# Selective scan on eight cores: last states copied by ScalarE four pairs at once, input weighed on VectorE, B for VectorE's products in PSUM

### What is the reference?

```python
delta = softplus(dts + dt_bias)                       # (K=4, d=256, L=4096)
def step(h, inp):                                     # h: (K, 256, 16)
    d_t, x_t, B_t, C_t = inp
    dA = exp(d_t[..., None] * As)
    h = dA * h + (d_t * x_t)[..., None] * B_t[:, :, None, :]
    y = einsum('bkdn,bkn->bkd', h, C_t)
    return h, y
_, ys = lax.scan(step, h0, (d_l, x_l, B_l, C_l))
# directions: row by row, column by column, and both reversed
```

### Which lines change?

Last states: VectorE's copy of each pair's last column is gone. The state buffers have one more column; the scan writes columns 1 to 512, GpSimd's C product writes columns 0 to 511, so that the last state stays in column 512, and ScalarE copies it for four pairs in one instruction. Reversed directions are now read in reversed order at their source, and all scans run forward. Input: u = delta*x moves from GpSimd (one 128x1024 product) to VectorE (two of 128x512, from PSUM), the sum delta is copied out of PSUM by ScalarE, and one step of the softplus is dropped. B: TensorE spreads B of VectorE's pairs over the partitions in PSUM (`ps_p`), only GpSimd's pairs load it by DMA, into one buffer. The pairs of GpSimd's inflow are 0, 2, 4, 6, 8 in place of 2, 4, 6, 10, 14; VectorE has 10, 12 and 14. The state ring has 8 slots in place of 7.

```diff
-POOL_N = (2, 4, 6, 10, 14)
+POOL_N = (0, 2, 4, 6, 8)
 DVE_PAIRS = HALF - len(POOL_N)
 POOL_LEAD = 2
 NEXT = 8
-HR = 7
+HR = 8
+SAVED = 4
+ROW_BUFS = 2
 RING = 4
 LAG = 3
 PUT = 3
 LEAD = 1
+LOG_SLACK = 2.0 ** -21
...
-        b_rep = p.sb("b_rep", [P, 2, CH])
-        h = [p.sb(f"h{s}", [P, 2, CH]) for s in range(HR)]
-        state = p.sb("state", [P, 2, PAIRS])
+        b_rep = p.sb("b_rep", [P, CH])
+        states = p.sb("h", [P, HR, 2, 1 + CH])
+        h = [states[:, s, :, 1:1 + CH] for s in range(HR)]
+        hc = [states[:, s, :, 0:CH] for s in range(HR)]
+        state = p.sb("state", [P, PAIRS, 2])
...
-            c = c if k < 2 else CB - 1 - c
-            part = slice(c * ROWS, (c + 1) * ROWS)
+            part, along = slice(c * ROWS, (c + 1) * ROWS), slice(None)
+            if k >= 2:
+                first = N // WW - 1 - c * ROWS
+                part, along = slice(first, first - ROWS if first >= ROWS else None, -1), slice(None, None, -1)
             if half is not None:
-                return some[:, half, part, :] if k % 2 == 0 else some[:, half, :, part].rearrange("p h w -> p w h")
-            return some[:, :, part, :] if k % 2 == 0 else some[:, :, :, part].rearrange("p f h w -> p f w h")
+                return some[:, half, part, along] if k % 2 == 0 else some[:, half, along, part].rearrange("p h w -> p w h")
+            return some[:, :, part, along] if k % 2 == 0 else some[:, :, along, part].rearrange("p f h w -> p f w h")
...
                 eng.wait_ge(y_summed, 2 * (x - HR) + 2)
+                eng.wait_ge(state_saved, (x - HR) // SAVED + 1)
             eng.wait_ge(u_loaded[q], 16 * QN * (t + 1))
-            eng.wait_ge(b_loaded[hf], 16 * (t + 1))
-            return eng.tensor_tensor(h[x % HR][:, :, :], u_rep[:, q], halves(b_rep[:, hf, :], 2), ALU.mult)
+            if n in POOL_N:
+                eng.wait_ge(b_loaded, 16 * (2 * t + hf + 1))
+                weight = b_rep[:, :]
+            else:
+                eng.wait_ge(b_spread, t + 1)
+                weight = ps_p[:, :]
+            return eng.tensor_tensor(h[x % HR], u_rep[:, q], halves(weight, 2), ALU.mult)
...
+                def spread_b(t):
+
+                    last = 2 * min(t + 2, T)
+                    pe.wait_ge(u_ready, last)
+                    pe.wait_ge(delta_ready, last)
+                    pe.wait_ge(spread_ready, 1)
+                    pe.matmul(ps_p[:, :], spread,
+                              rows[t % ROW_BUFS][0:2 * NS, :], start=True, stop=True).then_inc(b_spread, 1)
...
                 def prepare(n, t):
                     if n == 3 and t + 1 < T:
                         expand_dt(t + 1, 1)
-                    if n == 8 and t + 2 < T:
+                    if n == 8:
+                        spread_b(t)
+                    if n == 14 and t + 2 < T:
                         expand_dt(t + 2, 0)
                     if n in (9, 11) and t + 1 < T:
                         turn_u(t + 1, (9, 11).index(n))
-                    if n == 13 and t + 3 < T:
-                        project(t + 3)
-                    if n == 15 and t + 3 < T:
-                        turn_b(t + 3)
+                    if n == 12 and t + 2 < T:
+                        project(t + 2)
+                    if n == 14 and t + 2 < T:
+                        turn_b(t + 2)
...
-                        pe.matmul(ps_y[part * DB:(part + 1) * DB, f, :], cm("sum4"), h[x % HR][:, f, :],
+                        pe.matmul(ps_y[part * DB:(part + 1) * DB, f, :], cm("sum4"), hc[x % HR][:, f, :],
...
+                def copy_delta(t, half):
+
+                    act.wait_ge(u_ready, 2 * t + half + 1)
+                    act.activation(delta[:, half, :], ps_p[:, :], ACT.Copy).then_inc(delta_ready, 1)
+
+                def save(x):
+
+                    n = x % PAIRS
+                    act.wait_ge(scanned, 2 * (x + SAVED))
+                    act.activation(state[:, n:n + SAVED, :], states[:, x % HR:x % HR + SAVED, :, CH],
+                                   ACT.Copy).then_inc(state_saved, 1)
...
                 def prepare(n, t):
-                    if n == 0 and 0 < t < T - 2:
-                        copy_b(t + 2)
+                    if n == 0 and t + 1 < T:
+                        log_dt(t + 1, 0)
                     if n == 1 and t + 1 < T:
-                        log_dt(t + 1, 0)
                         square_dt(t + 1, 0)
+                    if n == 3 and t + 1 < T:
+                        copy_delta(t + 1, 0)
                     if n == 4 and t + 1 < T:
                         relu_dt(t + 1, 1)
                         abs_dt(t + 1, 1)
                         log_dt(t + 1, 1)
                     if n == 6 and t + 1 < T:
                         square_dt(t + 1, 1)
-                    if n == 9 and t + 2 < T:
+                    if n == 8 and t + 1 < T:
+                        copy_delta(t + 1, 1)
+                    if n == 13 and t + 2 < T:
+                        copy_rows(t + 2)
+                    if n == 14 and t + 2 < T:
+                        copy_b(t + 2)
+                    if n == 15 and t + 2 < T:
                         relu_dt(t + 2, 0)
                         abs_dt(t + 2, 0)
-                    if n == 11 and t + 2 < T:
                         exp_dt(t + 2, 0)
-                    if n == 14 and t + 3 < T:
-                        copy_rows(t + 3)
...
+                        if n % SAVED == 1 and x >= SAVED + 1:
+                            save(x - SAVED - 1)
...
+                dve.tensor_copy(spread.rearrange("p (n c) -> p n c", c=DB),
+                                inside(identity[0:2 * NS, KINDS * QN:(KINDS + 1) * QN], DB)).then_inc(spread_ready, 1)
...
-                def small_or_log(t, half):
+                def near_zero(t, half):
+
+                    v = 2 * t + half
+                    dve.wait_ge(sq_ready, v + 1)
+                    dve.scalar_tensor_tensor(ps_p[:, :], poly[:, half, :], 13.0 / 16.0, ps_p[:, :],
+                                             ALU.add, ALU.mult).then_inc(near_ready, 1)
+
+                def log_or_near(t, half):
 
                     v = 2 * t + half
                     dve.wait_ge(ln_ready, v + 1)
-                    dve.wait_ge(sq_ready, v + 1)
-                    dve.scalar_tensor_tensor(delta[:, half, :], ps_p[:, :], 0.02, delta[:, half, :],
-                                             ALU.is_lt, ALU.add).then_inc(far_ready, 1)
-                    dve.scalar_tensor_tensor(ps_p[:, :], poly[:, half, :], 13.0 / 16.0, ps_p[:, :],
-                                             ALU.add, ALU.mult).then_inc(near_ready, 1)
-
-                def join_delta(t, half):
+                    dve.wait_ge(near_ready, v + 1)
+                    dve.scalar_tensor_tensor(ps_p[:, :], delta[:, half, :], LOG_SLACK, ps_p[:, :],
+                                             ALU.add, ALU.min).then_inc(log_ready, 1)
+
+                def add_relu(t, half):
 
                     v = 2 * t + half
-                    dve.wait_ge(far_ready, v + 1)
-                    dve.wait_ge(near_ready, v + 1)
-                    dve.tensor_tensor(ps_p[:, :], ps_p[:, :], delta[:, half, :], ALU.min).then_inc(log_ready, 1)
                     dve.wait_ge(log_ready, v + 1)
-                    dve.tensor_tensor(delta[:, half, :], ps_p[:, :], relu[:, half, :], ALU.add).then_inc(delta_ready, 1)
-
-                def save(x):
-
-                    n = x % PAIRS
-                    last = CH - 1 if x // PAIRS // CB < 2 else 0
-                    dve.wait_ge(scanned, 2 * x + 2)
-                    dve.tensor_copy(state[:, :, n:n + 1], h[x % HR][:, :, last:last + 1]).then_inc(state_saved, 1)
-
-                def prepare(n, t):
+                    dve.tensor_tensor(ps_p[:, :], ps_p[:, :], relu[:, :], ALU.add).then_inc(sum_ready, 1)
+
+                def weigh(t, half):
+
+                    dve.wait_ge(sum_ready, 2 * t + half + 1)
+                    lines = [some.rearrange("p (a b) -> p a b", b=WW) for some in (u[:, half, :], ps_p[:, :])]
+                    dve.tensor_tensor(lines[0], lines[1], piece(xc, t, half), ALU.mult).then_inc(u_ready, 1)
+
+                def prepare(n, t, f):
                     if n in (2, 6) and t + 1 < T:
-                        small_or_log(t + 1, (2, 6).index(n))
-                        join_delta(t + 1, (2, 6).index(n))
+                        (near_zero, log_or_near)[f](t + 1, (2, 6).index(n))
+                    if n in (3, 7) and t + 1 < T:
+                        (add_relu, weigh)[f](t + 1, (3, 7).index(n))
...
                 def scan(t, n):
 
                     x = t * PAIRS + n
-                    order = slice(None) if t // CB < 2 else slice(None, None, -1)
                     if not is_turned(n):
                         wait_direct(dve, t, n)
+                    elif x >= HR:
+                        dve.wait_ge(state_saved, (x - HR) // SAVED + 1)
                     for f in range(2):
```

(120 more changed lines are left out.)

9 lines of the change are left out of this document (3 added, 6 removed).

### What did one profiled run look like?

One profiled execution on the slowest core, in us unless ns is written; L12 is line 12 of the kernel. 1 busy time (PEld: TensorE's weight loads), 2 busy tenths in 40 slices (PEclk: granted clock), 3 DMA queues, 4 the chain that ended last, 5 costly groups with the idle time before them and its releaser, 6 DMA issues. The chain is left out here.

```text
span 3741.4 us, 40096 instructions; the slowest of 8 cores (3664.7 to 3741.4 us)
## 1 busy us (share of the span) xinstructions
PE 2768.9 (74%) x12271; PEld 1505.6 (40%) x12271; DVE 2982.6 (80%) x3581; ACT 2414.7 (65%) x3781; POOL 1717.6 (46%) x745
## 2 busy tenths in 40 slices
PE   5667676766666666667666667879999999987776
PEld 2222222222222222222222222538989899873323
DVE  7768989888888888888888866667888787857884
ACT  2266666666666666666666643537777777737994
POOL 3168888888888888888888860000000000000001
PEclk8777878777877777777777777788898898977998
DMA  4053434342525352534343410005576656640000
GB/s 161 32 117 75 114 73 115 70 114 70 117 71 114 75 114 75 113 75 110 79 104 85 100 45 9 1 25 91 90 106 89 98 95 99 95 57 6 1 1 6
DMA packets 160726, 288.46 MB, mean 77 GB/s; under 512 B 23128, under 2 KB 98264, under 8 KB 158688
## 3 DMA queue, kind: packets, MB, share of 16 engines
q1 hardware_dynamic: 160512, 285.90, 36.8%
HBM read 140.58 MB, written 11.01 MB: 41 GB/s over the span
## 5 line engine op out<-in xcount | busy, mean ns | idle before, releaser
L1046 POOL TENSOR_TENSOR h<-h,c_rep 128x1024 f32<-128x1024 f32 x512 | 1207.1, 2358 | 366.6 <-DVE state L976 366.6
L2555 POOL TENSOR_TENSOR gpart<-glate 128x256 f32<-128x256 f32 x8 | 5.8, 724 | 1503.0 <-ACT glate L2510 1502.4
L1008 DVE TENSOR_TENSOR_SCAN h<-ps_da,state,h 128x512 f32<-128x512 f32 x448 | 567.9, 1268 | 138.2 <-issue 103.9
L713 PE MATMUL ps_inflow<-common_sb,ub_tok 128*128 128x128 f32 x2048 | 407.2, 342 | 334.9 <-DVE h L1008 328.8
L1008 DVE TENSOR_TENSOR_SCAN h<-da_sb,state,ps_inflow 128x512 f32<-128x512 f32 x448 | 563.3, 1266 | 80.6 <-ACT ps_da L919 71.7
L730 PE MATMUL ps_y<-h,common_sb 128*32 128x512 f32 x2048 | 588.5, 752 | 47.7 <-POOL h L1046 47.7
L713 PEld LDWEIGHTS ps_inflow<-common_sb,ub_tok 128*128 128x128 f32 x2048 | 279.4, 172 | 675.0 <-DVE h L1008 382.0
L919 ACT ACTIVATE da_sb<-d_rep,neg_a 128x512 f32<-128x512 f32 x512 | 355.4, 716 | 300.2 <-DVE h L1008 298.0
L875 ACT ACTIVATE ub_tok<-u_rows,b_tok 128x256 f32<-128x256 f32 x1024 | 451.5, 495 | 3.6
L1994 ACT ACTIVATE v_hi<-s_ps_v 128x512 fp32r<-128x512 f32 x512 | 305.8, 599 | 186.2 <-PE s_ps_v L1930 177.6
L919 ACT ACTIVATE ps_da<-d_rep,neg_a 128x512 f32<-128x512 f32 x512 | 340.9, 684 | 107.6 <-DVE h L1008 105.4
(11 more groups left out here) (355 smaller groups left out, 4718.6 us busy)
## 6 DMA issues: line engine op xcount, KB each, us to landing
d_rep<-delta SPq DMA_DIRECT2D x512, 128.0 KB, 3.8
xt<-poly SPq DMA_DIRECT2D x512, 128.0 KB, 3.6
phi_in<-phi_table SPq DMA_DIRECT2D x256, 256.0 KB, 5.0
c_rep<-staged_bc SPq DMA_DIRECT2D x128, 256.0 KB
b_rep<-staged_bc SPq DMA_DIRECT2D x64, 256.0 KB
xt<-in_x_cm_dram SPq DMA_DIRECT2D x8, 512.0 KB, 8.2
m_plus<-in_m_plus_dram SPq DMA_DIRECT2D x4, 1024.0 KB, 6.0
m_minus<-in_m_minus_dram SPq DMA_DIRECT2D x4, 1024.0 KB, 9.2
```

The costliest lines, as they stand in the source:

```text
L713: mm = pe.transpose(ps_r[f][:, i * P:(i + 1) * P], ub[hf][:, i, f * QUADS + q, :], identity)
L1008: dve.tensor_tensor_scan(h[x % HR][:, f, order], da[v % RING][:, order], inflow, start, ALU.mult, ALU.add).then_inc(scanned, 1)
L1046: pool.tensor_tensor(h[x % HR][:, :, :], h[x % HR][:, :, :], halves(c_rep[:, g, :], 2), ALU.mult).then_inc(hc_ready, 1)
```

### What were the times without the change?

| | |
|---|---|
| time, median of 3 runs | 3699.75 us |
| span of the profiled execution (slowest core) | 3741.4 us |
| the other cores | 3664.7 to 3738.0 us |
| scan instructions on the profiled core, first to last start | 207.0 to 2211.7 us |
| stretch 1000 to 1800 us of it: busy VectorE / GpSimd / ScalarE / TensorE | 700.2 / 657.6 / 544.1 / 532.9 us |
| 400 to 1800 us: idle of GpSimd before its C products, ended by VectorE's state copy | 249.3 us |

### Faster or slower?

Faster: a run takes 5.2% less time than it did.

The changed kernel takes 3502.75 us, the kernel before 3694.88 us (medians of 5 runs each); the ratio is 0.9476, with a 95% interval of 0.9452 to 0.95. That is 192 us less. Forecast were 3475 us, in a range of 3390 to 3590.

A forecast was written before the change was run, and what follows sets the result against it. GpSimd, coupled with VectorE, was taken as the floor: 52 us for a tile plus some 3 us of chain waits gave 55 to 56 us, 7 us less in 32 tiles, about 225 us. Predicted 3475 us, range 3390 to 3590.

The forecast's parts named there:

- forecast of about 225 us less: Scan stage: 55 to 56 us for a tile, 7 us less in each of 32 tiles; later stages unchanged.
- The copies were counted as 5 us: VectorE: removing 16 state copies in a tile, 6.4 us with some under the scans, saves about 5 us.
- B in PSUM was counted as 2 us of a tile: VectorE's three B products: 1.4 us each with B in PSUM, instead of 2.07; 2 us less for a tile.
- GpSimd was taken for the new floor: GpSimd, 49.5 us of instructions, coupled with VectorE: 30.7 us issuing, about 19 us VectorE, 2.4 us C product; 52 us.
- Busy time was forecast at 48 us: VectorE in a tile: near 48 us left without state copies and with shorter B products, from 54.9 us busy.
- strongest risk: ScalarE and TensorE, finishing one chain through one PSUM buffer, stall both partners 10 us a tile: 63 us, 3720 in total.
- The 3 us that the forecast itself added for this chain: ScalarE's waits in the chain through one PSUM buffer were to add some 3 us for a tile.
- this sum, 55 to 56 us: Time for a tile: 52 us of coupled GpSimd and VectorE work, plus some 3 us of ScalarE's chain waits.

### Why the forecast of about 225 us less came close, and where it was off

**The main cause of the measured 192 us is that the 16 state copies of a tile left VectorE, together with GpSimd's wait for them.** With one copy for each pair put back on VectorE and GpSimd's product behind it, as before the change, the changed kernel took 151 us more (ratio 0.9886 instead of 0.9476 to the kernel before). The rest, 42 us, is what all the other edits bring beside them (ratio 0.9886): input weighed on VectorE, B in PSUM, GpSimd's pairs moved together, one more slot. Of these only the place of B was tried by itself.

**The copies were counted as 5 us of VectorE's time in a tile, 160 us in all. The sum fits (151 us), its make-up does not.** Two costs lay in it. First, GpSimd could begin its product only after the copy, which itself stood behind the next pair's first scan. With the copies left on ScalarE and only GpSimd's product held back by that one scan, the kernel took 57 us more, without an instruction more on VectorE. Second, VectorE's time; the remaining 94 us (151 less 57, if the two add) are put down to it, but that part was not measured by itself. In the run that took 151 us more, VectorE was busy for 4.3 us more in a tile than in the changed kernel (50.7 against 46.4) and idle for as long (10.6 against 10.7), which suggests that the copies filled time that the later start alone would have left idle; so the two parts need not add.

**What a copy on VectorE costs is set by GpSimd, not by its size.** In the run with these copies back and no wait of GpSimd for them, a copy of 128x2 took 0.14 us with GpSimd idle and up to 2.2 us beside a running GpSimd instruction, and ended 0.03 us after that one. Four times as many columns, 128x8 for four pairs at once on VectorE, took 0.81 us in the mean, no more than the 0.99 us of the single ones. So the obvious half step would have been a loss: copies left on VectorE, and GpSimd freed from waiting for them, gave 0.99 us for each copy and 285 us more than the changed kernel, 2.5% slower than the kernel before. The Trainium skill says of this, in SBUF — State Buffer, Who interferes with whom, that a copy can enter a mode in which VectorE takes the pair of ports that it shares with GpSimd, and that whoever issues first has it for the whole instruction. The trace agrees as far as the wait goes: the copy begun at 1322.44 us ended at 1324.60, GpSimd's product begun at 1322.38 ended at 1324.57. The mode itself does not show in it. ScalarE's copies, one for each pair, took 0.187 to 0.209 us, whatever GpSimd did.

**Either half of "four pairs at once, by ScalarE" is enough.** One copy for each pair on ScalarE cost 4 us more than the change, four at once on VectorE 1 us more; neither is clear of noise. Four at once on VectorE were busy for 3.3 us in a tile, and that went into time in which VectorE would have waited. Given up together, as one copy for each pair on VectorE, they cost the 151 or 285 us above; the 16 copies were busy for 5.6 us in a tile in the first of these runs (127.9 us of 1400), and GpSimd waited for them besides.

**B in PSUM was counted as 2 us of a tile, about 64 us in all; this term is the one that was mis-sized.** The product did fall from 2.06 to 1.21 us (1.4 was expected), 2.5 us in a tile. But with its second input in SBUF again, and all else as changed (the matmul that spreads B too), the kernel lost only 8 us, within the intervals (ratio 0.9497 with 0.9478 to 0.9516, against 0.9476 with 0.9452 to 0.95). VectorE's busy time rose there by 43 us of 1400 and its waits fell by 43. Of the three products only one met a running product of GpSimd for long (2.76 us), and the others took 1.20 us; that GpSimd now makes no inflow while VectorE makes its three is a likely reason, not tried by itself. The same page of the Trainium skill has a VectorE instruction with two SBUF inputs contend with a GpSimd instruction that reads SBUF, and one with a single SBUF input, outside the mode named above, not. The trace agrees on both: 1.22 us with the second input in PSUM and 2.76 us with both in SBUF, each begun beside a running product of GpSimd.

**GpSimd was taken for the new floor, with 52 us for a tile and 3 to 4 us of stalls. That step failed.** GpSimd was busy for 45.8 us of a tile of 57.1 and waited 277 us of 1400 for scans. Its own work was less than counted as well: 16 of its 21 instructions in a tile took 2.18 us and not 2.36. What held VectorE most was TensorE's order, once in a tile before pair 5, for 3.7 to 5.8 us, some 154 us over the stage (some 92 before the change). TensorE may overwrite the one PSUM buffer of the dt chain only when ScalarE has copied delta out of it; it waited 5.37 us for that with the transposes for pair 5 queued behind, and behind the matmuls that bring y. The profile puts this wait down to ScalarE's exp, whose own end lay 2.9 us before the scan. Issuing those transposes first, and nothing else, took 64 us off (ratio 0.9303), and the wait fell from 4.46 to 1.06 us. The kernel before has the same wait, 3.48 us in the tile looked at, behind a TensorE that waits for VectorE's delta; that it grew because ScalarE's copy of delta now stands in between fits the order of the instructions, and was not tried by itself.

**Busy time was forecast at 48 us of VectorE in a tile, and was 46.4.** The wrong part is what came with it: its idle time was to be 7 to 8 us and rose from 8.2 to 10.7. What the forecast named as its strongest risk, that ScalarE and TensorE stall both partners through the one PSUM buffer by 10 us in a tile, was the right place with twice the size. The 3 us that the forecast itself added for this chain have the right size: the wait before pair 5 grew by 1.9 us in a tile. But they were added to GpSimd's 52 us, which held nothing. That this sum, 55 to 56 us, comes near the 57.1 us measured, which are 46.4 us of work and 10.7 us of waits on VectorE, is partly luck.

### What carries over to other kernels?

Before an instruction is moved or a wait is dropped, look at what runs on GpSimd in that moment: a tiny copy on VectorE can take as long as the GpSimd instruction that it meets, and a handover that looks like a pure loss may be what keeps the two apart. On an engine that waits in every tile, busy time counts only beyond what its waits take up (3.3 us more in a tile cost nothing here), so find the wait that ends last, and read the queues of all engines that it could be, not just the one that the profile names. In an in-order queue, work that is ready goes ahead of work that waits for another engine.

### What did the runs show of the hardware?

- GpSimd's 128x1024 product of h and C took 2.358 us in the kernel before (minimum 2.337) and 2.180 us after (maximum 2.213). It took 2.177 us with the product in place, so the shift by one column is not the reason. The two halves of a state slot are 513 columns apart after and 512 before; whether that is the reason was not tried. GpSimd's product of u and B into the same slots hardly moved in the mean, 2.358 to 2.347 us.
- GpSimd can be held too: its product took 3.01 us instead of 2.18 where VectorE had begun a product with two SBUF inputs 0.22 us before it.
- VectorE's 128x512 product of delta and x took 0.67 us in the directions that read x row by row and 1.00 us in those that read it column by column.
